# Nine more products on ones: two in the warm-up, three and four ahead of two waits of TensorE

## The chip, the cores and the metric

One Trainium2 chip, eight cores, one program on all of them; each core computes one of the eight sequences and no core talks to another. The metric is the device time in microseconds of the slowest core. All data are float32 unless a row says bf16; a float32 matmul stands in the trace as two passes, each with its own weight load (LDWEIGHTS, engine name PEld), while a transpose has one.

## The reference

`x` is 8 x 256 x 256 (one 256 x 256 sequence for each core), the context is 256 x 256 for each core. Four residual blocks follow each other:

```python
x = x + L0_xattn(layernorm(x), ctx)     # 16 heads of 16; relative positions clipped to +-16:
                                        #   logits += q . rel_k[clip(k - q)], out += w . rel_v[clip(k - q)]
x = x + L0_ffn(layernorm(x))            # router picks 1 of 4 experts (argmax), 256 -> 1024, gelu, 1024 -> 256, layernorm
x = x + L1_xattn(layernorm(x), ctx)     # 16 heads, causal and masked softmax
x = x + L1_ffn(layernorm(x))            # activations rounded to 8 bits, weights to -1, 0, 1
```

## The kernel before, in words

**Tiling.** A core's 256 tokens are two tiles of 128; 256 columns are two chunks of 128. Scores, softmax and transposed probabilities go pair of heads by pair of heads: 32 pairs, 8 for each tile and layer (`scores n`, `probs_T n`).

**Order.** Each engine has its own program, written out by hand, with semaphores between them. TensorE runs a fixed start (warm-up, transposes of the normalised x, projections of queries and keys, scores against the relative keys), and then walks the list `ORDER`, a table of steps. An engine executes strictly in its order, so whatever TensorE waits for also holds back all steps behind it.

**The start.** `keep_warm` (L857) issues products of a column of ones, broadcast to 128 x 128, with itself, into a bank that nobody reads; twelve of them (L860) fill TensorE's time until VectorE has normalised the first tile (`XN`, L634). Then come four transposes of XN (L867), which ScalarE copies out (L536), and after a wait for the pack with the query weights (`pack_q`, a DMA) the query projection (L854 with `start_mem,w_mem`). The scores against the relative keys (L882) go to ScalarE and VectorE, which build the band; ScalarE's queue writes it to a scratch in HBM (L555, `e_scr<-band`). SyncE's queue waits for that write and for GpSimd's zeroing of `rel` (L453), then reads the scratch back with skewed rows into `rel` (L402). TensorE's key projection (L854 with `wf_mem,w_mem`) waits for GpSimd's padding of the key weights (`w_mem` L450), which waits for `pack_k`.

**The first band.** The probabilities of the first eight pairs are written to a second scratch (L411, `w_scr<-w`), read back skewed (L413, `band<-w_scr`) and cut by VectorE (`band` L748). TensorE's step `band_T 0` (L999: six transposes) waits for L748; it stands in `ORDER` behind `probs_T 9`. Behind it on TensorE stand `scores 14`, `scores 15`, the products with the relative values (`rel_v 0`), the output projection, and by L1017 the feed-forward block. `band_T 1` is the same step for the second tile, among the products of the experts.

```python
                elif step == "band_T":
                    if n == 0:
                        pe.wait_ge(k1_ready, 1)
                        pe.wait_ge(v1_ready, 1)

                    pe.wait_ge(tail_masked, n + 1)
```

The end of the program is the last rounded product (L854 with `wb_bf,start_mem`), VectorE's last step and the store.

Of the kernel before, what the change touches and what calls it, by code (L numbers as in the profile page):

```python
# [47 lines left out]
S_RING, W_RING, WT_RING = 3, 3, 6  # L48
TILE = (1, 0)
KEYS = (S, S, S, P)  # L50
WARM_UP = 12


SETUP_PACKS = {
# [106 lines left out]
def _program(nc, x, mask, consts, packs, late, rows_in, b1, w1_in, wf_in, out):  # L161
    with ExitStack() as stack:
# [122 lines left out]
        PT, PO, SIDE_A, SIDE_B = 3, 5, 6, 7  # L285
# [4 lines left out]
        CHAIN_A, CHAIN_B = (SIDE_A, 0), (SIDE_B, 1)  # L290
        DOWN, N2T, Q1 = ((2, 0), (SIDE_A, 0)), ((PT, 0), (SIDE_A, C * P)), ((PT + 1, 0), (SIDE_B, 0))

        def bank(n):
            return PS[:, n, :]
# [553 lines left out]
        def _(pe):  # L848
# [8 lines left out]
            def keep_warm(free_bank, products):  # L857

                for _ in range(products):
                    TE.matmul(bank(free_bank)[:, 0:P], ones[:, :].broadcast_to([P, P]), ones[:, :].broadcast_to([P, P]), start=True, stop=True)  # L860
            pe.wait_ge(ones_made, 1)
            keep_warm(PO, WARM_UP)
            pe.wait_ge(const_loaded, 16)
            for u in range(T):
                pe.wait_ge(xn_ready, u + 1)
                for c in range(C):
                    ins = TE.transpose(bank(XT_BANK[u])[:, c * P:(c + 1) * P], XN[:, u, c * P:(c + 1) * P], ident)  # L867
                ins.then_inc(xT_psum, 1)

            pe.wait_ge(pack_loaded["q"], 16)  # L870
            for u in range(T):
# [37 lines left out]
            for step, n in ORDER:  # L909
# [80 lines left out]
                elif step == "band_T":  # L990
                    if n == 0:
                        pe.wait_ge(k1_ready, 1)
                        pe.wait_ge(v1_ready, 1)

                    pe.wait_ge(tail_masked, n + 1)
                    for m in range(6):
# [174 lines left out]
```

## Time and profile before

| | us |
|---|---|
| median of 3 runs | 139.86 |
| lowest, highest | 138.8, 142.34 |
| span of the profiled execution, slowest core (5) | 140.9 |
| spans of its eight cores | 134.8 to 140.9 |
| PE busy on core 5 | 125.3 (89% of the span) |
| DVE, ACT, POOL busy | 81.7, 60.7, 43.2 |

No time but its span is on record for the profiled execution. The median of the three runs is 1.0 us below that span, the lowest run 2.1 below, the highest 1.4 above. A row of the page's fifth part and of the groups by line gives a line, an engine, the operation, what it writes and reads, how many, and busy time; "idle before" is how long the engine had nothing to run, and what released it.

### The profile page before, as it was taken

To read this page: it belongs to the slowest core of one execution; us is meant where nothing else is said; L and a number is where in the kernel's file an instruction comes from. 1 tells how busy PE (TensorE), PEld (TensorE's weight loads), DVE (VectorE), ACT (ScalarE), POOL (GpSimd) and SP (SyncE) were. 2 spreads that over 40 slices of the span, in tenths; PEclk is the share of its full clock that TensorE was granted. 3 is DMA by queue.
4 is the path that set the end of the run, shared out by engine and by line. 5 is a ranking of instruction groups with operands and counts; after the bars stand their busy time and mean duration, and the time that the engine had idled before them with its cause. 6 is when DMAs were issued, how large, how long until landed. Compare 5 with 4: busy or idle time off the path is not lost.

```text
span 140.9 us, 2851 instructions; the slowest of 8 cores (134.8 to 140.9 us)
## 1 busy us (share of the span) xinstructions
PE 125.3 (89%) x1000; PEld 110.0 (78%) x1000; DVE 81.7 (58%) x327; ACT 60.7 (43%) x181; POOL 43.2 (31%) x61
## 2 busy tenths in 40 slices
PE   7987999999995699799999999999999899998621
PEld 7866888898674588679999999999998669885300
DVE  6742916999994266781014354400338698778982
ACT  3134166999995145210610110020029777799000
POOL 8409999993403720142103200300000212000110
PEclk9999999999999689999999999999999999999975
DMA  4898271979934199913394000000000000000002
GB/s 112 164 332 253 62 233 55 154 188 323 331 138 115 17 224 293 357 48 112 50 287 191 0 5 0 0 0 5 0 0 0 0 0 5 2 2 0 5 0 74
DMA packets 7370, 14.57 MB, mean 103 GB/s; under 512 B 1628, under 2 KB 3932, under 8 KB 7356
## 3 DMA queue, kind: packets, MB, share of 16 engines
q0 software_dynamic: 1840, 6.95, 17.8%
q1 hardware_dynamic: 4828, 6.52, 17.1%
q10 hardware_dynamic: 688, 0.92, 1.8%
q8 instruction: 8, 0.13, 0.4%
q14 instruction: 6, 0.05, 0.1%
HBM read 11.24 MB, written 2.87 MB: 100 GB/s over the span
## 4 chain that ended last, share of the span: by engine, by line
PE 48%; DMA 14%; ACT 11%; DVE 10%; issue 8%; POOL 4%; SPq 3%; DVEq 0%; ACTq 0%
PE PS L854 28%; PE PS L932 7%; ACT w L577 6%; PE PS L1047 5%; DMA w_scr<-w 5%; DMA rel<-e_scr 4%; ACT rel L577 3%; PE PS L962 3%; POOL rel L453 3%; DMA band<-w_scr 3%; DMA FN<-in_pack_k 3%; DVE sm L702 2%; PE PS L999 2%; ACT wt L536 1%; PE PS L982 1%
## 5 line engine op out<-in xcount | busy, mean ns | idle before, releaser
L577 ACT ACTIVATE rel<-sm,mx 128x256 f32<-128x256 f32 (+1 forms) x48 | 24.7, 548 | 6.5 <-DVE mx L702 5.5
L438 POOL TENSOR_TENSOR rs<-rs,minus_half 128x1 f32<-128x1 f32 x10 | 5.9, 595 | 64.0 <-DVE rs L630 63.9
L702 DVE CUSTOM_DVE_ANT_0 sm<-PS,rel 128x256 f32<-128x256 f32 x32 | 18.0, 614 | 3.1 <-issue 3.1
L932 PE MATMUL PS<-k,q 128*128 128x256 f32 x64 | 16.5, 398 | 0.0
L854 PE MATMUL PS<-w,w_mem 128*128 128x128 f32 x128 | 15.8, 278 | 0.0
L854 PE MATMUL PS<-rel,w_mem 128*128 128x128 f32 x128 | 15.6, 278 | 0.0
L854 PEld LDWEIGHTS PS<-rel,w_mem 128*128 128x128 f32 x128 | 14.9, 192 | 0.3
L854 PEld LDWEIGHTS PS<-w,w_mem 128*128 128x128 f32 x128 | 14.9, 192 | 0.2
L608 ACT ACTIVATE w<-PS 128x512 f32<-128x512 f32 x4 | 2.4, 597 | 28.4 <-PE PS L854 28.4
L932 PEld LDWEIGHTS PS<-k,q 128*128 128x128 f32 x64 | 12.4, 204 | 1.6
L962 PE MATMUL PS<-const_mem,rel 128*128 128x128 f32 x80 | 12.0, 280 | 1.4 <-ACT wt L536 1.3
L702 DVE CUSTOM_DVE_ANT_0 sm<-PS,mask_add 128x256 f32<-128x256 f32 (+1 forms) x32 | 9.9, 352 | 4.3 <-issue 2.8
L962 PEld LDWEIGHTS PS<-const_mem,rel 128*128 128x128 f32 x80 | 9.3, 162 | 3.7 <-ACT rel L577 1.7
L932 PE MATMUL PS<-k,w 128*128 128x256 f32 (+1 forms) x64 | 11.6, 327 | 0.0
L536 ACT ACTIVATE wt<-PS 128x512 f32<-128x512 f32 (+1 forms) x19 | 9.3, 517 | 4.8 <-PE PS L962 4.8
L577 ACT ACTIVATE w<-sm,mx 128x256 f32<-128x256 f32 x16 | 10.2, 752 | 1.3 <-DVE mx L702 1.3
L932 PEld LDWEIGHTS PS<-k,w 128*128 128x128 f32 x64 | 9.6, 191 | 0.6
L577 ACT ACTIVATION_READ_ACCUMULATOR rel<-sm,mx 128x1 f32 x48 | 9.3, 194 | 0.0
L712 DVE COPY wt<-PS 128x512 f32<-128x512 f32 (+1 forms) x13 | 8.2, 644 | 0.8 <-PE PS L962 0.7
L982 PE MATMUL PS<-wt,v 128*32 128x128 f32 x224 | 7.8, 276 | 0.0
L1047 PE MATMUL PS<-wf_mem,w 128*128 128x256 f32 x32 | 7.4, 379 | 0.0
L807 DVE TENSOR_SCALAR w<-PS,const_mem 128x256 f32<-128x256 f32 x4 | 1.7, 476 | 9.7 <-PE PS L854 9.7
(164 smaller groups left out, 221.1 us busy)
## 6 DMA issues: line engine op xcount, KB each, us to landing
w_mem<-in_w POOLq DMA_DIRECT2D x8, 512.0 KB, 8.9
rel<-e_scr SPq DMA_DIRECT2D x8, 158.0 KB, 3.2
wf_mem<-in_wf POOLq DMA_DIRECT2D x1, 1024.0 KB, 9.6
e_scr<-band ACTq DMA_DIRECT2D x2, 384.0 KB, 4.3
band<-w_scr SPq DMA_DIRECT2D x2, 384.0 KB, 3.6
late_mem<-in_late POOLq DMA_DIRECT2D x1, 768.0 KB, 10.5
w_scr<-w SPq DMA_DIRECT2D x4, 158.0 KB, 5.0
w_scr<-rel SPq DMA_DIRECT2D x4, 158.0 KB, 5.4
```

What stands on the lines that cost most here:

```text
L438: Gp.tensor_tensor(rs[:, n:n + 1], rs[:, n:n + 1], minus_half[:, :], ALU.pow).then_inc(rs_ready, 1)
L453: Gp.memset(rel0[:, :, :, :], 0.0).then_inc(zeros_made, 1)
L536: return A.activation(dst, src, ACT.Copy)
L577: ins = A.activation(dst, sm[:, n % S_RING, i, 0:nk], ACT.Exp, bias=mx[:, a, h:h + 1], scale=-1.0, accum_out=sums[:, a, h:h + 1])
L702: ins = V.tensor_tensor_reduce(out=sm[:, n % S_RING, i, 0:nk], in0=bank(n % S_RING)[:, i * S:i * S + nk], in1=added, scale=1.0, scalar=3.0 ...
L712: V.tensor_copy(*copy_of(n)).then_inc(wt_sbuf[0], 1)
L854: ins = TE.matmul(dst, lhsT, rhs, start=i == 0, stop=i == len(pairs) - 1, **kw)
L932: ins = TE.matmul(bank(n % S_RING)[:, i * S:i * S + nk], q, k, start=True, stop=True)
L962: ins = TE.transpose(bank(PT + slot % 2)[:, (i * T + kt) * P:(i * T + kt + 1) * P], src, ident)
L982: ins = TE.matmul(bank(PO)[ROWS * r:ROWS * (r + 1), g * P:(g + 1) * P], v, wt[:, pair % WT_RING, kt, i, :], start=first, stop=last, skip_g ...
L999: ins = TE.transpose(dst, band[:, n, o, R * j:R * (j + 1), :].rearrange("p j h -> p (j h)"), ident)
L1047: ins = TE.matmul(part(DOWN[n // 2], D), gelu_T[:, i, :], wf[:, i, :], start=i == 0, stop=i == IC - 1)
```

## The change

`WARM_UP` goes from 12 to 14. Three products on ones are issued after the transposes of XN, ahead of the wait for the query weights. Four more are issued in `band_T 0`, behind the waits for `k1_ready` and `v1_ready` and ahead of the wait for the band, into bank 6, where the transposes of the band go next. No wait is added, removed or moved, and no other engine's program changes.

```diff
-WARM_UP = 12
+WARM_UP = 14
+WAIT_FOR_QUERIES = 3
+WAIT_FOR_BAND = 4
...
                 ins.then_inc(xT_psum, 1)
+            keep_warm(PO, WAIT_FOR_QUERIES)
 
             pe.wait_ge(pack_loaded["q"], 16)
...
                         pe.wait_ge(k1_ready, 1)
                         pe.wait_ge(v1_ready, 1)
+                        keep_warm(CHAIN_A[n], WAIT_FOR_BAND)
 
                     pe.wait_ge(tail_masked, n + 1)
```

The changed program's order on TensorE at the start (line numbers are those of the changed kernel; L862 is the products on ones, L869 the transposes of XN, L856 the projections):

```order
L849 UNCONDITIONAL_BRANCH
L862 MATMUL PS<-ones 128x128 x14
L869 MATMUL PS<-const_mem,XN 128x128 x4
L862 MATMUL PS<-ones 128x128 x3
L856 MATMUL PS<-start_mem,w_mem 128x128 x8
L885 MATMUL PS<-Y,start_mem 128x256 x2
```

The three stand between the transposes and the queries; nothing changed places. And around the first band (L965 transposes probabilities, L985 weighs the values, L1003 transposes the band, L935 is the scores):

```order
L965 MATMUL PS<-const_mem,rel 128x128 x4
L985 MATMUL PS<-wt,v 32x128 x16
L965 MATMUL PS<-const_mem,rel 128x128 x4
L862 MATMUL PS<-ones 128x128 x4
L1003 MATMUL PS<-const_mem,band 128x128 x6
L935 MATMUL PS<-k,q 128x256 x4
```

The four stand directly ahead of the band's transposes and hence of all that follows them.

## Rows read from the trace of the kernel before

**Rows 1.** Spans of the cores and mean granted TensorE clock
```profile
core 1: 134.8 us, clock 0.977
core 4: 140.7 us, clock 0.970
core 5: 140.9 us, clock 0.970
core 7: 139.1 us, clock 0.978
```

**Rows 2.** Core 5, timeline of PE at the first band: start, us, instructions [idle before]
```profile
42.48 1.08 PE L982 MATMUL PS<-wt,v 128*32 128x128 f32 x32
43.50 0.71 PE L962 MATMUL PS<-const_mem,rel 128*128 128x128 f32 x4
47.16 1.50 PE L999 MATMUL PS<-const_mem,band 128*128 128x128 f32 x6 [2.95 <-DVE band L748]
48.45 2.95 PE L932 MATMUL PS<-k,q 128*128 128x256 f32 x8
...
57.88 0.44 PE L1017 MATMUL PS<-const_mem,FN 128*128 128x128 f32 x2 [0.78 <-DVE FN L634]
```

**Rows 3.** The same of core 4
```profile
46.47 1.24 PE L999 MATMUL PS<-const_mem,band 128*128 128x128 f32 x6 [2.38 <-DVE band L748]
```

**Rows 4.** The same of core 7, and its second band
```profile
45.39 0.85 PE L999 MATMUL PS<-const_mem,band 128*128 128x128 f32 x6 [1.24 <-DVE band L748]
46.07 1.89 PE L932 MATMUL PS<-k,q 128*128 128x256 f32 x8
...
54.44 0.44 PE L1017 MATMUL PS<-const_mem,FN 128*128 128x128 f32 x2 [0.78 <-DVE FN L634]
...
64.85 0.87 PE L999 MATMUL PS<-const_mem,band 128*128 128x128 f32 x6 [1.61 <-DVE band L748]
```

**Rows 5.** The same of core 1, which had its band in time
```profile
42.89 0.85 PE L999 MATMUL PS<-const_mem,band 128*128 128x128 f32 x6
```

**Rows 6.** Core 5 by stretches: busy of each engine, PEclk, DMA share, GB/s
```profile
46.00:48.00 2.00, 0.84 (x4) 0.88 (x5) 0.78 (x2) 0.00 (x0) 1.17 (x2) 0.79 0.04 3
48.00:50.00 2.00, 2.00 (x8) 1.72 (x7) 0.00 (x0) 0.87 (x2) 2.00 (x4) 0.50 0.48 63
```

**Rows 7.** Core 5, the chain of waits ahead of the first band: start, us, what
```profile
36.13 6.56 DMA w_scr<-w
42.70 3.84 DMA band<-w_scr
```

**Rows 8.** Core 7's warm-up and queries, PE timeline
```profile
0.88 5.49 PE L860 MATMUL PS<-ones 128*128 128x128 f32 x24 [0.88 <-POOL minus_half L440]
6.16 0.98 PE L867 MATMUL PS<-const_mem,XN 128*128 128x128 f32 x4
7.84 2.05 PE L854 MATMUL PS<-start_mem,w_mem 128*128 128x128 f32 x16 [0.70 <-DMA w_mem<-in_pack_q]
9.72 1.03 PE L882 MATMUL PS<-Y,start_mem 128*128 128x256 f32 x4
```

**Rows 9.** Core 0's start, PE timeline, and its clock by stretches
```profile
0.88 4.73 PE L860 MATMUL PS<-ones 128*128 128x128 f32 x24 [0.88 <-POOL minus_half L440]
7.92 3.68 PE L854 MATMUL PS<-start_mem,w_mem 128*128 128x128 f32 x16 [0.83 <-DMA w_mem<-in_pack_q]
...
8.00:10.00 2.00, 2.00 (x10) 2.00 (x11) 0.98 (x4) 0.37 (x1) 0.00 (x0) 0.51 1.10 282
```

**Rows 10.** Core 1's start, PE timeline
```profile
6.64 0.44 PE L867 MATMUL PS<-const_mem,XN 128*128 128x128 f32 x2 [0.17 <-DVE XN L634]
7.03 2.03 PE L854 MATMUL PS<-start_mem,w_mem 128*128 128x128 f32 x16
```

**Rows 11.** SyncE's queue on core 5: who waited for whom, us, times, longest
```profile
SPq L402 <- POOL rel L453: 1.0, 1, 1.0
```

**Rows 12.** The same of core 1
```profile
SPq L402 <- POOL rel L453: 0.2, 1, 0.2
```

## The prediction
> **What bounds the kernel now.** First the cores, since the metric is the slowest: they do the same work, and spans run from 134.8 us on core 1 to 140.9 on core 5 [rows 1]. So the question is what sets cores 5, 4 and 7 apart. PE's timeline at the first band answers most of it. Core 5 finishes its transposes at 44.21 (43.50 + 0.71), then sits idle 2.95 us for the band and starts at 47.16 [rows 2]; core 4 idles 2.38 [rows 3], core 7 1.24 [rows 4], and core 1 starts at 42.89 with no wait [rows 5]. Before the wait stand two DMAs through HBM, 6.56 and 3.84 us [rows 7], which no product touches. Then the clock: in core 5's stretches the granted clock falls to 0.79 and 0.50 right after the wait, that is from 2.4 to 1.2 GHz for a few microseconds, in which PE is busy and so pays for it [rows 6]. From the band's transposes to L1017, the first work of the feed-forward block, core 5 needs 57.88 - 47.16 = 10.72 us [rows 2] and core 7, whose pause was shorter, 54.44 - 45.39 = 9.05 [rows 4]. **The low clock costs core 5 1.67 us**. The lateness goes through to the end: core 5 starts its band 1.77 us after core 7 and reaches L1017 3.44 after it, and ends 1.8 later, because core 7 in turn waits 1.61 us for its second band [rows 4]. The balance closes: 3.44 - 1.61 = 1.83.
>
> **The prices.** A pass of a product on ones takes (6.16 - 0.88) / 24 = 0.22 us at the low clock (warm-up, rows 8). At the high clock the nearest row is the query projection, the same shape: (9.72 - 7.84) / 16 = 0.118 us [rows 8]. A product is two passes: 0.44 or 0.24 us.
>
> **Four products at the band: 8 x 0.118 = 0.94 us.** On cores 5, 4 and 7 they lie wholly in idle time (2.95, 2.38, 1.24 us), and cost nothing there; the wait shrinks to 2.01, 1.44 and 0.30. Behind the waiting step stand the last two pairs of scores and everything up to the feed-forward block, but these waited for the band anyway. Where the band is in time, as on core 1 [rows 5], all 0.94 us goes onto the path: 134.8 becomes 135.7, which is far from being the slowest. What they may give is the clock. The profile brackets it: a pause of 1.24 us left the clock up [rows 4], pauses of 2.38 and 2.95 did not. The new pauses of 1.44 and 2.01 lie between. 1.44 is nearest to the pause that kept the clock, 2.01 nearly in the middle. Bounds: 0 and 1.67 us on each of the two cores. I take 1.67, somewhat better than even for core 4 and about even for core 5, since what the clock loses to is the whole quiet neighbourhood, and 0.94 us of work is now right in front of the pause.
>
> That neighbourhood is where a rule could count. On core 5 the products stop at 43.56 (end of L982) and begin again at 48.45 with L932; between are only transposes and the pause, 4.9 us [rows 2]. After the change the part without products is the pause of 2.01 and the band's transposes at full clock, 46.07 - 45.39 = 0.68 [rows 4], 2.7 in all. Core 7 had 1.24 + 0.68 and, ahead of it, transposes like those of core 5 (0.71), 2.6 in all, and kept its clock. The Trainium skill, "TensorE: Matmul & The Clock Gate", Part 4, says that a transpose does not count as busy for the clock as a product does. By that rule core 5 would end up like core 7 and the gain of 1.67 would be near certain; counted by idle time alone it is a coin toss. Core 0 speaks against the rule's comfort: between its warm-up, which ends at 5.61, and its queries at 7.92 lie 2.3 us without products, and its clock was at 0.51 in the next stretch [rows 9].
>
> **Three products ahead of the query weights: 6 x 0.118 = 0.71 us.** Core 7 has an idle of 0.70 us there for `pack_q` [rows 8], so they fit, to within 0.01. **Two in the warm-up: 0.47 us** at the high clock, 0.88 at the low. On cores 5 and 7 the warm-up runs right up to the transposes, which follow without idle time; the clock rises about there, so I take 0.5. Together the queries start some 0.2 to 0.5 us later on these cores, 0.7 on core 1, where they followed the transposes at once [rows 10]. Who waits for them: the band's write to HBM. But SyncE's queue waited last for GpSimd's zeroing, by 1.0 us on core 5 [rows 11] and 0.2 on core 1 [rows 12]. So this costs nothing on core 5, and on core 1 0.7 - 0.2 = 0.5 us. If GpSimd were faster, all of it would show. On the other side stands core 0: its clock fell in this very gap and its queries took 3.68 us [rows 9] where core 7's took 2.05 [rows 8], 1.63 more. Five more products fill that gap. Core 0 is not among the slowest here, so in this execution it brings nothing; in one where the slowest core has it, up to 1.6.
>
> **Sum on the profiled execution.** Core 5: 140.9 - 1.67 = 139.2. Core 4: 140.7 - 1.67 = 139.0. Core 7: 139.1, unchanged. Core 1: 134.8 + 0.94 + 0.5 = 136.2. The slowest is then 139.2. What is late next is the second band: core 7's wait of 1.61 shows that a core whose clock stays up meets it, so part of the gain may come back there (up to 1.6, rows 4). The span was 1.0 us above the median of the three runs, and the lowest run is 138.8, which I read as an execution in which no slow core lost its clock. So a median without the loss lies between 138.8 and 139.2; **I predict 139.0**, a gain of 0.9 on the median.
>
> **The rivals.**
> - *The clock falls anyway* on at least one of the late cores. For it: a pause of 2.01 is closer to 2.38 than to 1.24, both cores have to be saved for the maximum to move, and core 0's clock fell with 0.83 us as its longest single idle [rows 9]. Against it: the work right before the pause. The maximum stays where core 4 or 5 holds it, and the time is 139.9, the median before.
> - *The products stand in the way.* In an execution whose slowest core gets its band in time, or nearly, nothing hides the products: + 0.94 at the band and + 0.5 at the start, as on core 1. 139.9 + 1.4 = 141.3, slower than before. It decides from where the slowest core's wait for the band is under 0.94 us. Against it: the three slowest cores wait 1.24 us and more, and lateness of the band is what makes a core the slowest.
> - *Both clock losses go.* The slowest core had lost its clock at the start too, as core 0 did: 139.9 - 1.67 - 1.1 (of the 1.63, what GpSimd's and the DMA's slack of 0.2 to 1.0 leaves, the middle) = 137.1. For it: the highest run, 142.34, has room for such a pile. Against it: nothing like it holds the maximum in this profile.
>
> That the change does something other than it says can be left out; the order on TensorE shows the nine products and no other move.
>
> **Chances.** Clock kept on the late cores: 0.44. It falls anyway: 0.32. Products in the way: 0.14. Both losses gone: 0.10. The range takes in the likeliest case with the scatter of the maximum (the three runs spread over 3.5 us), the second, and the near parts of the last two: 137.3 to 141.2. About 2% (2.8 us) is what a measurement can tell from no change. Faster than 137.1 needs the last case or a lucky spread on top of the first: 0.11. Slower than 142.7 needs more than the 1.4 us of the second rival: 0.05. Within: 0.84.
>
> **What would show it.** After the change: eight more passes of L862 in front of the first band on each core and the idle ahead of L1003 about 0.94 us shorter where there was one; the granted clock at 1.00 from 46 to 52 us on the cores whose pause is longest, and 9.05 us from the band's transposes to the first transposes of FN instead of 10.72; no low clock before 14 us on any core; early cores about 1.4 us longer than 134.8. The prediction is wrong if late cores show 0.50 behind the band as before, if their bands come still later because the DMAs now collide in another way, or if the second band takes back what the first gave.

## The result: slower, by 0.7 to 1.6%

The changed kernel's median is 142.0 us (4 runs, 140.97 to 143.29) beside 140.55 for the kernel before (138.8 to 142.34): 1.45 us more, or 1.0%. The ratio of the executions that are compared is 1.016, 95% interval 1.008 to 1.024. Two more measurements gave 1.0074 (1.0024 to 1.0124) and 1.0084 (1.0022 to 1.0145). So it is slower, probably by 1.1 us or so; 139.0 was forecast, within 137.3 to 141.2. The ratios, and every mean that is not said to be over all executions, leave out executions more than 1.5% above the fastest of the same kernel, or with one die over 1% longer at a lower clock (33 of the 96 of the kernel before that came with the experiments, and the profiled one below, at 143.29), and so leave out many in which a single core lost its clock.

Cores of the changed kernel's profiled execution, for [rows 1]:

```profile
core 0: 137.5 us, clock 0.990
core 3: 135.5 us, clock 0.981
core 7: 141.5 us, clock 0.976
```

The slowest core's span is 0.6 us longer than it was, the fastest's 0.7 (135.5, and 134.8 in [rows 1]). TensorE of the slowest core, 7, at its two bands, for [rows 2 to 4] (start, us, instructions, idle before):

```profile
6.92 0.83 PE L862 MATMUL PS<-ones 128*128 128x128 f32 x6
8.35 2.05 PE L856 MATMUL PS<-start_mem,w_mem 128*128 128x128 f32 x16 [0.60 <-DMA w_mem<-in_pack_q]
...
44.16 1.06 PE L862 MATMUL PS<-ones 128*128 128x128 f32 x8
45.05 0.82 PE L1003 MATMUL PS<-const_mem,band 128*128 128x128 f32 x6
...
54.07 0.44 PE L1021 MATMUL PS<-const_mem,FN 128*128 128x128 f32 x2 [0.79 <-DVE FN L636]
...
65.67 0.96 PE L1003 MATMUL PS<-const_mem,band 128*128 128x128 f32 x6 [2.80 <-DVE band L750]
66.43 0.31 PE L856 MATMUL PS<-w,b_parts 128*128 128x128 bf16 x1
66.53 3.53 PE L856 MATMUL PS<-w,w_mem 128*128 128x128 f32 x16
```

At the first band no wait is left: four products take 45.05 - 44.16 = 0.89 us. VectorE ends its cut of the band here at 44.92, so they fill a wait of some 0.7 us and reach 0.1 us beyond it. From there to the first transposes of FN the core needs 9.02 us, with its clock up. The long wait stands at the second band now, 2.80 us, and behind it a group of products that takes 2.00 us on other cores takes 3.53. The stretches say why (busy PE, PEld, DVE, ACT, POOL, then PEclk, DMA share, GB/s), as [rows 6] did for the first band:

```profile
64.00:66.00 2.00, 0.33 (x3) 0.33 (x4) 0.44 (x1) 0.00 (x0) 0.57 (x1) 1.00 0.02 8
66.00:68.00 2.00, 2.00 (x13) 1.94 (x12) 0.00 (x0) 1.31 (x3) 0.95 (x2) 0.58 0.44 84
```

The chain ahead of that wait is two transfers, for [rows 7] (start, us, what):

```profile
52.12 7.58 DMA w_scr<-rel
59.72 5.42 DMA band<-w_scr
```

So this execution lost its clock at another wait, in which the change put nothing.

### The profile page after: what moved, and what is told of

Its sections match the earlier page's. It is cut to its first block, busy times and chain, and to the rows that moved or that the text cites. A ratio compares the mean times of both kernels' runs of the same rounds, so it can differ in the third digit from the quotient of the medians.

```text
span 141.5 us, 2887 instructions; the slowest of 8 cores (135.5 to 141.5 us)
## 1 busy us (share of the span) xinstructions
PE 126.3 (89%) x1018; PEld 111.8 (79%) x1018; DVE 81.8 (58%) x327; ACT 60.7 (43%) x181; POOL 43.2 (31%) x61
## 3 DMA queue, kind: packets, MB, share of 16 engines
HBM read 11.24 MB, written 2.87 MB: 100 GB/s over the span
## 4 chain that ended last, share of the span: by engine, by line
PE 46%; DMA 18%; ACT 12%; issue 10%; DVE 8%; SPq 3%; POOL 1%; DVEq 0%; ACTq 0%
PE PS L856 29%; DMA band<-w_scr 7%; ACT w L579 6%; DMA w_scr<-rel 5%; PE PS L935 5%; ACT rel L579 5%; PE PS L1051 5%; DMA w_scr<-w 3%; DMA FN<-in_pack_k 3%; SPq L413 2%; PE PS L965 2%; PE PS L903 1%; ACT wt L538 1%; DVE sm L704 1%; PE PS L985 1%
## 5 line engine op out<-in xcount | busy, mean ns | idle before, releaser
L856 PE MATMUL PS<-w,w_mem 128*128 128x128 f32 x128 | 17.3, 295 | 0.0
L856 PEld LDWEIGHTS PS<-w,w_mem 128*128 128x128 f32 x128 | 16.5, 209 | 0.2
L856 PE MATMUL PS<-rel,w_mem 128*128 128x128 f32 x128 | 15.6, 278 | 0.0
L935 PE MATMUL PS<-k,q 128*128 128x256 f32 x64 | 15.5, 379 | 0.0
L856 PEld LDWEIGHTS PS<-rel,w_mem 128*128 128x128 f32 x128 | 14.9, 192 | 0.3
L965 PE MATMUL PS<-const_mem,rel 128*128 128x128 f32 x80 | 12.1, 280 | 1.5 <-ACT wt L538 1.3
L935 PEld LDWEIGHTS PS<-k,q 128*128 128x128 f32 x64 | 11.6, 190 | 1.3
L965 PEld LDWEIGHTS PS<-const_mem,rel 128*128 128x128 f32 x80 | 9.3, 162 | 3.8 <-ACT rel L579 1.7
L935 PE MATMUL PS<-k,w 128*128 128x256 f32 (+1 forms) x64 | 11.6, 327 | 0.0
L935 PEld LDWEIGHTS PS<-k,w 128*128 128x128 f32 x64 | 9.6, 191 | 0.6
L862 PE MATMUL PS<-ones 128*128 128x128 f32 x42 | 7.2, 340 | 0.9 <-POOL minus_half L442 0.9
L985 PE MATMUL PS<-wt,v 128*32 128x128 f32 x224 | 7.8, 276 | 0.0
L862 PEld LDWEIGHTS PS<-ones 128*128 128x128 f32 x42 | 6.8, 253 | 0.9 <-POOL minus_half L442 0.9
```

Source lines behind the costliest of these rows:

```text
L856: ins = TE.matmul(dst, lhsT, rhs, start=i == 0, stop=i == len(pairs) - 1, **kw)
L935: ins = TE.matmul(bank(n % S_RING)[:, i * S:i * S + nk], q, k, start=True, stop=True)
L965: ins = TE.transpose(bank(PT + slot % 2)[:, (i * T + kt) * P:(i * T + kt + 1) * P], src, ident)
L985: ins = TE.matmul(bank(PO)[ROWS * r:ROWS * (r + 1), g * P:(g + 1) * P], v, wt[:, pair % WT_RING, kt, i, :], start=first, stop=last, skip_g ...
```

## Which executions is one profile? A second look at the kernel before

The kernel before, unchanged, profiled once more:

> The kernel before once more, for a second profile of it. Theory 1 (the profile that the prediction read showed rare waits): at the first band no core, or one, waits over 2 us, no core shows a low clock before 130 us, the slowest core spans 136.5 to 138 us. Rival (that profile was typical): two or more cores wait over 2 us and lose their clock behind it, slowest span 140 or more.

```profile
core 0: 134.7 us, clock 0.986
core 3: 136.0 us, clock 0.985
core 6: 134.2 us, clock 0.988
core 7: 138.4 us, clock 0.978
```

Its cores waited 0, 0, 0.69, 1.13, 0, 0.59, 0 and 1.00 us at the first band; none over 2 us, and none lost its clock there. Core 6 had its band without a wait:

```profile
41.76 0.71 PE L962 MATMUL PS<-const_mem,rel 128*128 128x128 f32 x4
42.47 0.85 PE L999 MATMUL PS<-const_mem,band 128*128 128x128 f32 x6
```

The slowest core, 7, waited 1.00 us at the first band, more than the four products take:

```profile
45.68 0.85 PE L999 MATMUL PS<-const_mem,band 128*128 128x128 f32 x6 [1.00 <-DVE band L748]
```

The runs of the kernel before that came with the experiments list span and clock of each core. Over all 96 executions the slowest core spans 137.2 us in the median and 141.3 at most; 12 of the 96 have a core of 139 us or more, and one has a longer one than the 140.9 of [rows 1]. The fastest core spans 134.6 in the mean, the mean of the eight 135.8. A mean granted clock under 0.972, where [rows 1] has 0.970 for the two cores that lost it at the band, stands on 18 of the 768 cores. It is a rough mark, used for comparisons: of 23 cores that show the low clock ahead of 127 us in the 20 profiles it finds 15. **The profile that the prediction read was an unusual execution**: three of its eight cores had lost the clock, two of them at the first band.

The loss is not absent, though, and the metric sees it more often than a single core does. The 18 marked cores lie in 17 of the 96 executions and are the slowest core in 15. The slowest core of these 17 spans 138.6 us in the mean, that of the other 79 137.3. An estimate from this of what the losses, wherever they fall, cost the metric in the mean: 17/96 x 1.3 = 0.2 us, or 0.4 if the mark finds 15 of 23.

The same lists hold the time beside the spans. In all 243 executions on record with both, the time is 1.75 to 1.94 us above the span of the slowest core, 1.86 in the mean. So the execution of [rows 1] took some 142.8 us, an estimate: 2.9 above the median of 139.86, and above the highest of the three runs.

## The experiments on the change's parts

"Mean up" is the mean over the eight cores of the executions compared, against the kernel before on the same chip, measured together. Its standard error is 0.1 to 0.2 us, that of the rise of the slowest core 0.2 to 0.5.

**The whole again**, no edit, twice.

> The changed kernel as it is, in five more rounds beside the kernel before. The first comparison gave a ratio of 1.016. Theory 1, the products stand in the way: each core's span is longer by what of 0.94 us at the band and 0.5 us at the start nothing hides, so the fastest core of an execution goes from 134.8 to about 136.0 and the mean over the eight cores rises by 0.5 to 1.2 us; ratio 1.004 to 1.010. Theory 2, the second band: where the first band no longer makes a core wait, the write and the read-back of the second one meet the loads of the expert weights, TensorE waits 1.5 to 2.8 us at the second band on several cores and one of them loses its clock there; the slowest core gains 1.5 to 2.5 us, the fastest 0 to 0.5; ratio 1.010 to 1.018. Theory 3, scatter of the slowest of eight cores and nothing else: ratio 0.995 to 1.005.

> The changed kernel once more, beside its parts on one chip. If the parts interact: mean over the cores 0.8 to 1.1 us above the kernel before, ratio 1.006 to 1.010. If the earlier difference to the parts was scatter between chips: mean up 0.4 to 0.6, ratio 1.002 to 1.006.

Ratios 1.0074 and 1.0084; mean up 0.80 and 0.63 us; fastest core up 1.08 and 0.46, slowest 0.91 and 1.24. Theory 1 (products in the way) fits the first of these; the slowest core's excess over the mean's is what theory 2 would claim, and is not clear of the scatter.

**The band alone**, twice.

```diff
-WARM_UP = 14
-WAIT_FOR_QUERIES = 3
+WARM_UP = 12
+WAIT_FOR_QUERIES = 0
```

> Only the four products at the first band. Theory 1: 0.94 us on every core whose band is in time, 0 on those that wait longer; fastest core 135.7, ratio 1.000 to 1.006. Theory 2: the slowest core is that with the latest second band, ratio 1.000 to 1.010. Theory 3: 0.995 to 1.005. If my prediction's step on the clock holds at all, cores with waits of 2.3 to 3 us in the kernel before show no low clock here, and the mean over eight cores falls by up to 0.4 us.

> The four at the band alone, on the chip of the three others, as their common zero: mean up by 0.3 to 0.5 us, fastest core by 0.6 to 0.9 (measured 0.7 before), slowest by 0 to 0.3; ratio 1.000 to 1.004.

Ratios 1.0037 (1.0000 to 1.0075) and 1.0048 (0.9994 to 1.0102); mean up 0.42 and 0.56. Over all executions no core of 144 is under the mark of 0.972. The waits of the second look say what the mean should do: on each core the products cost 0.89 us less its wait, and not less than nothing, which is 0.51 us in the mean of its eight cores, an estimate that fits. Core 4 of the first of these shows the price; VectorE cuts the band at 41.81 (first row), TensorE could have gone on at about 42.3, and the products hold it until 43.06:

```profile
41.81 0.44 DVE L750 TENSOR_TENSOR band<-band,const_mem 128x272 f32<-128x272 f32 x1
...
42.16 1.06 PE L862 MATMUL PS<-ones 128*128 128x128 f32 x8
43.06 0.82 PE L1003 MATMUL PS<-const_mem,band 128*128 128x128 f32 x6
```

**Three times the dose**: `WAIT_FOR_BAND = 12`, the rest as in the band alone.

> Twelve products at the first band, none added elsewhere: three times the dose. A product costs 0.235 us at the high clock, so twelve take 2.8 us. Theory 1: a core whose band is in time is later by 2.8 us, one that waits 1.2 us by 1.6, and the mean over the cores rises by about 1.5 to 2; ratio 1.010 to 1.018. Theory 2: what is late at the first band is taken off the wait at the second, so the slowest core moves less than 1 us; ratio below 1.007. Theory 3 cannot hold if the ratio is over 1.007.

Ratio 1.0142 (1.0085 to 1.0200); mean up 2.15 us, fastest core up 2.5, slowest 1.9. Core 3:

```profile
42.15 2.84 PE L862 MATMUL PS<-ones 128*128 128x128 f32 x24
44.83 0.82 PE L1003 MATMUL PS<-const_mem,band 128*128 128x128 f32 x6
```

The 24 passes take 2.68 us; eight more products than in the band alone take 1.8 us, and the fastest core is 1.86 later than there, the mean 1.7. Theory 3 (scatter) is out, and theory 2's size (less than 1 us on the slowest core) with it. But waits do absorb part of the delay: in this profile no core waits at either band, and the spans lie within 1.0 us (136.8 to 137.8), where those of the second look spread over 4.2. The second band of core 5 in the band alone, and of the slowest core, 6, here:

```profile
62.83 0.87 PE L1003 MATMUL PS<-const_mem,band 128*128 128x128 f32 x6 [1.84 <-DVE band L750]
63.73 0.82 PE L1003 MATMUL PS<-const_mem,band 128*128 128x128 f32 x6
```

**The start alone**, twice: `WAIT_FOR_BAND = 0`.

> Fourteen in the warm-up and three ahead of the query weights, none at the band. Theory 1: half a microsecond at most, on the cores whose query weights come early; ratio 1.002 to 1.005. Theory 2: the start decides when the bands are written, so what the start shifts moves the later transfers, and most of the loss is in here already; ratio 1.006 to 1.015. Theory 3: 0.995 to 1.005. If the start's products save the clock in the gap ahead of the queries (low on one core of the kernel before), no core shows a low clock before 14 us.

> The start's two additions together once more (fourteen in the warm-up, three ahead of the queries, none at the band). Alone they measured 0.998 and 0.997, together 1.007, each pair against its own runs of the kernel before. If they cost only together (the longer warm-up takes the slack ahead of the transposes, and the three then fall past the arrival of the query weights), 1.003 to 1.008 again. If 1.007 was the scatter of the slowest core, 0.997 to 1.002, and most of the changed kernel's loss lies at the band.

Ratios 1.0070 (1.0026 to 1.0115) and 0.9987 (0.9943 to 1.0031), on two chips; mean up 0.61 and 0.32. The two ratios disagree, so the start's share is only known as 0 to 0.6.

**Its halves**: only `WARM_UP = 14`, then only `WAIT_FOR_QUERIES = 3`.

> Fourteen products in the warm-up, nothing else added. The start's part was measured as 1.007 (17 products more or less than 2 us in all) against the kernel before. If the query weights or XN arrive later than the warm-up's end, two more cost nothing: ratio 0.998 to 1.001. If on cores with a slow warm-up (0.44 us a product) they push the transposes, up to 0.9 us on these: ratio 1.001 to 1.004, the mean over the cores up by 0.1 to 0.3 us.

> Three products ahead of the query weights, nothing else added. If these are the start's cost (0.71 us in front of weights that mostly have landed by then): fastest core up by 0.3 to 0.6, ratio 1.003 to 1.007, and the sum with the warm-up's ratio gives the start's 1.007. If the start's cost is a clash of transfers that needs both, each alone is below 1.002.

Ratios 0.998 (0.9944 to 1.0015) and 0.997 (0.9935 to 1.0005), mean down 0.10 and up 0.03: neither costs anything that can be seen alone. Core 3 of the kernel with the queries' three:

```profile
6.92 0.83 PE L862 MATMUL PS<-ones 128*128 128x128 f32 x6
7.59 1.95 PE L856 MATMUL PS<-start_mem,w_mem 128*128 128x128 f32 x16
```

In the second look at the kernel before the queries started at 7.03 to 8.22 us; with the three products they never start before 7.58. That is the 0.5 us forecast for cores with early weights, and the spans do not show it: the slack ahead of GpSimd's padding and zeroing, [rows 11, 12], is where it probably goes, which is not shown.

**The band with one half each**: `WARM_UP = 12`, then `WAIT_FOR_QUERIES = 0`, the other parts as changed.

> The four at the band and the three ahead of the queries, warm-up as before. The three push the queries of a core whose weights have landed by 0.5 to 0.7 us, and with them the probabilities that stand ahead of the first band; if that is what makes the start cost, mean up by 0.6 to 1.0 us, near the whole. If the warm-up is it: up by 0.3 to 0.4, as the band alone.

> The four at the band and fourteen in the warm-up, none ahead of the queries. By theory 1 the two more end before the query weights land on most cores and cost nothing: mean up by 0.3 to 0.4 us, as the band alone. If the longer warm-up is the cost: 0.6 to 1.0.

Ratios 1.0042 (0.9975 to 1.0110) and 1.0014 (0.9952 to 1.0077); mean up 0.53 and 0.47. Beside the whole's 0.63 and the band alone's 0.56, on the same chip, all four are one number within their errors. There is no clear interaction: the four products at the band make most of the rise of the mean, the start the rest.

**Do the products save the clock here?** Over all executions a clock under 0.972 stands on 3 of 464 cores with products at the band (the changed kernel and its parts, with 4 or 12) and on 2 of 384 with those at the start alone, against 18 of 768 without. In the profiles no core of 72 with an addition at the start shows a low clock ahead of 14 us, against 4 of the 88 without one. So they probably do save some; it is worth less than they cost.

## The experiments on the step in dispute: does work ahead of a wait keep the clock?

The kernel before, its first band made late on purpose; nothing of the computation is left out:

```diff
                     sp.wait_ge(w_written[t], 16 * RG)
+                    if t == 0:
+                        sp.dma_start(band[:, t, :, 0:R, :].rearrange("p o j h -> p o (j h)"), skewed(w_scr[t], 0, R)).then_inc(held_up, 16)
+                        sp.wait_ge(held_up, 16)
```

> The kernel before, with the first band made late on purpose: SyncE's queue reads a third of the band once and waits for it before it reads the whole band. A small read takes about 2 us to land, so all eight cores should wait 2 to 3.5 us at the first band, like the two slowest cores in the profile that the prediction read. Ratio 1.015 to 1.03. Step in dispute: a pause of 2.4 to 3 us costs the clock (1.67 us each). If it holds, most of the eight cores show a low clock behind the band and need 10.7 us from the band's transposes to the first transposes of FN instead of 9.05; if it was chance there, few do.

> The late first band without products, on one chip with the next run: mean over the cores 2.5 to 3.5 us above the kernel before, a quarter of the cores with a mean granted clock under 0.972, the mark of a loss ahead of the end.

The extra read moves 128 KB and takes 3.6 us to land on core 0 of the first's profile, more than was expected. Ratios 1.0191 (1.0096 to 1.0287) and 1.0304 (1.0245 to 1.0363). In 8 executions 20 of 64 cores are under 0.972. Core 6 of the second's profile waited as long as core 5 in [rows 2] and lost its clock:

```profile
45.70 1.51 PE L1003 MATMUL PS<-const_mem,band 128*128 128x128 f32 x6 [2.97 <-DVE band L752]
47.01 3.62 PE L936 MATMUL PS<-k,q 128*128 128x256 f32 x8
```

On its cores the waits were 2.92, 3.75, 2.12, 0.87, 2.48, 2.87, 2.97 and 3.69 us; all but the 2.92 and the 0.87 lost the clock. In the first's profile 2.83, 2.67 and 1.74 kept it, 3.23 and more lost it. Between 2.1 and 3.0 it goes either way.

The same with the four products ahead of the wait, warm-up and queries as before:

> The same late band with the four products ahead of the wait and no other added. The products now cost nothing, as 0.94 us lie in a wait of 2 to 3.5. If the prediction's step holds (work ahead of the pause keeps the clock), fewer cores lose the clock than without them and the mean over the cores is 0.3 to 1.2 us below that of the late band alone; if not, equal within 0.2 us.

> The late first band with four products ahead of it. If the step holds: half as many cores with a clock under 0.972 or fewer, the mean 0.4 to 1.0 us below the run without products. If it does not: the same share within a third, the mean within 0.2 us. With a share of a quarter and 1.67 us for each loss, the most that can be had is 0.4 to 0.8 us.

Ratios 1.0223 (1.0126 to 1.0319) and 1.0249 (1.0196 to 1.0301). 10 of 72 cores under 0.972 instead of 20 of 64; the mean over the cores 138.15 instead of 138.71 us, 0.56 less (plus or minus 0.26). Over all executions it is 14 of 88 instead of 29 of 88, and 0.56 us again. The slowest core, which is the metric, does not gain clearly: 140.6 instead of 140.7 us. In the second's profile no core lost its clock at the band; the longest wait that was left is core 1's:

```profile
42.58 1.06 PE L866 MATMUL PS<-ones 128*128 128x128 f32 x8
46.03 0.87 PE L1007 MATMUL PS<-const_mem,band 128*128 128x128 f32 x6 [2.40 <-DVE band L754]
46.74 1.89 PE L939 MATMUL PS<-k,q 128*128 128x256 f32 x8
```

One core of the first's profile still lost it behind a wait of 2.64. The mark counts losses at the start too; counted in the traces, the clock was lost at the first band on 11 of 16 cores without the products and on 1 of 16 with them. So the step holds in direction, and not as a guarantee.

What it does not show is that work just ahead of a wait helps beyond making it shorter. The waits that were left average 1.24 us, those without products 3.04, which is 0.9 more than the products account for: in these two profiles the bands also came sooner. Only two waits with products are left above 1.87 us, the 2.40 that kept the clock and the 2.64 that lost it. The prediction's "about even" for a pause of 2 us was fair. The first pair alone (a difference of 0.3 between the means of 3 and 4 executions) would not have shown the gain.

## Real work in front of the wait instead of products

**Both bands' transposes later, on all engines**: in the order of steps `band_T 0` goes behind `scores 14`, `band_T 1` behind `up 2`, `rel_v 1` behind `up 3`.

> No product added. In the order of steps the first band's transposes go behind one more pair of scores (scores 14), the second band's behind two more groups of the experts' products (up 2, and up 3 ahead of the relative values). Where a core waits for its band it now has 0.9 and 1.9 us of real work ahead of the wait. If the spread of the cores is made by these two waits, the slowest core gains what of 1 to 3 us it waited, the fastest nothing: ratio 0.990 to 0.997. If the waits only move (the later band's write starts from the same probabilities), ratio 0.998 to 1.003.

Ratio 1.0117 (1.0065 to 1.0170), mean up 2.1. Every core waits 1.68 us at the first band, since the table moves VectorE's cut too: it now stands behind VectorE's share of `scores 14`. Core 3, TensorE, then VectorE:

```profile
42.86 1.03 PE L932 MATMUL PS<-k,q 128*128 128x256 f32 x4
45.57 0.85 PE L999 MATMUL PS<-const_mem,band 128*128 128x128 f32 x6 [1.68 <-DVE band L748]
...
44.47 0.60 DVE L702 CUSTOM_DVE_ANT_0 sm<-PS,rel 128x256 f32<-128x256 f32 x1
44.99 0.43 DVE L748 TENSOR_TENSOR band<-band,const_mem 128x272 f32<-128x272 f32 x1
```

**On TensorE alone**:

```diff
+TENSOR_ORDER = moved(moved(ORDER, ("band_T", 0), ("scores", 14)), ("band_T", 1), ("up", 2))
```

> No product added and only TensorE's order changed: scores 14 ahead of the first band's transposes, up 2 ahead of the second's; VectorE and ScalarE keep theirs. In the run before it, VectorE's cut of the band had moved too and made every core wait 1.68 us. Real work instead of products in front of the wait: 0.9 us that has to be done anyway. If a core's wait at the bands is what it loses, the slowest core gains 0.5 to 1.5 us and the fastest 0; ratio 0.990 to 0.997. If the first band's transposes are needed sooner than the scores (they stand ahead of the longer chain), those 0.9 us come back: 1.000 to 1.005.

Ratio 1.0037 (1.0000 to 1.0074); fastest core up 1.4, mean up 0.9, slowest 0.5. Without waits to fill, a pair of scores ahead of the band delays the longer chain by its 0.87 us like the products do. Neither beats the kernel before, and nothing that was run is faster than it beyond its interval.

## Why the prediction was wrong, point by point

- *What bounds the kernel*: read correctly for that one execution, and taken for the rule. **This is the step that failed.** The sum takes 1.67 us off cores 5 and 4 and lets the products cost the late cores nothing. But three of that execution's eight cores had lost the clock, where 18 of 768 are marked, and its time was some 142.8 us.
- *From the span to the time*: the prediction set its span of 140.9 beside times and found it 1.0 us above the median. Like for like it is 2.9 above, and the sum's 139.2 for the slowest core is a time of 141.1, which is itself above the median of 139.86. So the sum on that execution says nothing about the median, and the 139.0 came from two scales mixed. That the lowest run, 138.8, lies near the sum's 139.2 supported nothing.
- *The price of a product*: 0.235 us forecast; 0.89 / 4 = 0.22 measured. Right.
- *Four products cost nothing on late cores, 0.94 on early ones*: it agrees with the runs. But the sum was made for the late ones, and in the six profiles whose first band has neither products nor an added delay, 35 of 48 cores wait less than 0.94 us: mean up 0.42 to 0.56 from the band.
- *Three ahead of the queries, two in the warm-up*: the later start of the queries (7.58 at the earliest) came as forecast for core 1. "Costs nothing" where GpSimd binds agrees with the halves, the mean up 0.3 to 0.6 with both does not; this term stays between 0 and 0.6.
- *The clock*: shorter waits do keep it more often, but the gain was sized by the rate in one profile (2 of 8 cores at the band, 1 of 8 at the start). With 1.67 us a loss and 18 of 768 cores, all losses cost, by the estimates above, 0.04 us in the mean of the cores, 0.06 if the mark finds 15 of 23, and 0.2 to 0.4 on the slowest. Spent: 0.6 to 0.8 and 0.9 to 1.2. "No low clock before 14 us", one of the signs named, did come.
- *The rule on transposes*, weighed against [rows 9]: the Trainium skill, "TensorE: Matmul & The Clock Gate", Part 4, says they do not count as products do. By that reckoning the late kernel's core 2 (wait 2.12, and the transposes on both sides, 3.7 us without products) should fare better than its core 0 with 2.92 and the same transposes (4.2 us); it lost its clock, and core 0 kept it. Counted either way, length alone does not decide here.
- *The rival "products stand in the way"*, given 0.14, is nearest to what happened: its 141.3 against 142.0, and the mean rises with the number of products as it says. But its condition was on the slowest core (a wait under 0.94 us), and that is not what the profiles show: without products or added delay at the first band the slowest core waited 2.95, 1.00, 1.94, 0.95, 1.44 and once 0. That its 1.4 us is near the measured rise is therefore partly luck.
- *The second band takes back what the first gave*: seen in the profile after (2.80 us and a lost clock on core 7) and in three more of the changed kernel and its parts (1.96, 2.25, 2.86; of these the 2.25 lost the clock). But the kernel with only two more in the warm-up has it too (3.21), so it is not shown to come from the change. Open, too, is why the slowest core rose by 0.9 to 1.2 us where the mean rose by 0.6 to 0.8: at the first band it should have been spared the most.

## What to carry to other kernels

Work that only fills a wait has a sure price on every core and every execution without the wait, and a gain that is its rate times the loss: ask both rates of many executions before adding it, and take one profile of the slowest core as one draw, which may be the tail. A rare loss on one core is less rare on the slowest of eight. Compare spans with spans and times with times. What made the wait is on the side that is late (the two transfers ahead of the band); shortening that was not tried here. When a shared order of steps is edited, read every engine's row, as the one that produces may move with the one that waits.

## What the runs showed of the hardware

The 20 profiles hold 320 starts of the two bands, 110 of them behind a wait. Up to 1.87 us none was followed by the low clock. Of 21 between 1.94 and 2.97 us 11 were, in no order of length: 1.94 and 2.12 lost it, 2.86 and 2.92 did not. Of eight from 3.21 to 5.90 all were. And a loss can cost more than 1.67 us: core 6 above, with its wait of 2.97, went low during the wait already and needed 11.82 us (45.70 to 57.52) where core 7 of [rows 4] needed 9.05.

```profile
57.52 0.44 PE L1021 MATMUL PS<-const_mem,FN 128*128 128x128 f32 x2 [0.77 <-DVE FN L638]
```

At the program's start the granted clock and the durations differ: the profile shows 1.00 while a pass of a product on ones takes 0.22 us in [rows 8], twice the 0.11 (0.89 / 8) that it takes at the band. So "at the low clock" there is read from the duration and not from the clock.
